# Output projection of an attention and expert layer in three passes over split operands

## The edit

The projection multiplies `h_hi`, `h_lo` with `wo_hi`, `wo_lo` in three passes. ScalarE writes `h_hi` and VectorE `h_lo` for every tile; ScalarE and GpSimd split `wo` in turn 1. `wo` is loaded into the place of the query weights `wq` once these are centred; the attended rows go to the used `x_t` columns of their tile. The rows' transpose moves ahead of the gates, and three staging places remain.

```diff
-STAGES = 4
+STAGES = 3
...
-    wq_c, wo = (sb(n, KT * DIM) for n in ("wq_c", "wo"))
-
-    attn_both = sb("attn_both", 2 * DIM)
-    wq, attn, attn_t = attn_both[:, :], attn_both[:, 0:DIM], attn_both[:, DIM:2 * DIM]
+    wq_c = sb("wq_c", KT * DIM)
+    wo_hi, wo_lo = sb("wo_hi", KT * DIM, F32R), sb("wo_lo", KT * DIM, F32R)
+
+    w_in_full = sb("w_in_full", KT * DIM)
+    wq = wo = w_in_full[:, :]
...
             sp.dma_start(turned[:, 3:9, :], xt_tiles[:, 3:9, :]).then_inc(s["xt2_in"], 16)
-            sp.dma_start(wo[:, :], wot).then_inc(s["wo_in"], 16)
+            sp.wait_ge(s["centred"], 1)
+            sp.dma_start(wo, wot).then_inc(s["wo_in"], 16)
...
             query_scale(0)
             for i in range(TILES):
+                if i == 1:
+                    pool.wait_ge(s["wo_high"], 1)
+                    for kt in range(KT):
+                        pool.tensor_tensor(wo_lo[:, cols(kt)], wo[:, cols(kt)], wo_hi[:, cols(kt)].bitcast(F32),
+                                           ALU.subtract).then_inc(s["wo_low"], 1)
...
             for i in range(TILES):
+                if i == 1:
+                    act.wait_ge(s["wo_in"], 16)
+                    act.activation(wo_hi[:, :], wo, ACT.Copy).then_inc(s["wo_high"], 1)
                 if live(i - 3):
                     normed_rows(i - 3)
...
                     copied(q_hi[:, :], q_b[:, 0:DIM], "q_ps", i + 2, "q_high")
+                if live(i - 1):
+                    copied(h_hi[:, :], a_b[:, 0:DIM], "at_ps", i, "at_out")
                 if live(i - 4):
                     logits(i - 4)
-                if live(i - 1):
-                    copied(attn_t[:, :], a_b[:, 0:DIM], "at_ps", i, "at_out")
...
+            def attended_low(t):
+                dve.wait_ge(s["at_out"], t + 1)
+                tt(h_lo[:, :], a_b[:, 0:DIM], h_hi[:, :].bitcast(F32), ALU.subtract).then_inc(s["at_low"], 1)
...
                     query_low(i + 1)
+                if live(i - 1):
+                    attended_low(i - 1)
+                if live(i + 1):
                     stats_mean(i + 1)
                     stats_variance(i + 1)
...
             placed(before)
+            attended_low(TILES - 1)
             shared_low(4)
...
             def projected(t):
                 if t == 0:
-                    pe.wait_ge(s["wo_in"], 16)
-                pe.wait_ge(s["at_out"], t + 1)
+                    pe.wait_ge(s["wo_low"], KT)
+                pe.wait_ge(s["at_low"], t + 1)
                 for kt in range(KT):
-                    last = mm(a_b[:, 0:DIM], attn_t[:, cols(kt, P)], wo[:, cols(kt)],
-                              start=kt == 0, stop=kt == KT - 1)
+                    last = product(a_b[:, 0:DIM], [v[:, cols(kt, P)] for v in (h_hi, h_lo)],
+                                   [v[:, cols(kt)] for v in (wo_hi, wo_lo)], start=kt == 0, stop=kt == KT - 1)
...
                     queries(i + 1)
+                if live(i - 1):
+                    attn_transposed(i - 1)
                 if live(i - 4):
                     gates(i - 4)
                 pe.wait_ge(s["exped"], 2 * i + 1)
                 probs_transposed(i, 0, 4)
-                if live(i - 1):
-                    attn_transposed(i - 1)
```

More of the change, by code:

```diff
@@ L260, in layer_kernel @@
         "x0_in x1_in x2_in x3_in xt0_in xt1_in xt2_in xt3_in ctx_in wk_in wq_in wv_in wo_in gate_in bias_in "
-        "w_in0 w_in1 w_in2 w_in3 split_hi split_lo "
-        "filled masked pads_done k_ps k_high k_low k_masked head_rows v_ps v_out v_stored v_in0 v_in1 v_done "
+        "w_in0 w_in1 w_in2 split_hi split_lo "
+        "filled masked pads_done k_ps k_high k_low k_masked head_rows v_ps v_out v_stored v_in0 v_in1 v_done wo_high wo_low "
         "mean_ps centred "
         "ln1_step rstd1_done q_ps q_high q_low s_ps maxed peak_ps peak_out shifted exped pt_ps pt_out "
-        "pv_ps inv_done normed at_ps at_out o_ps x1_done ln2_step rstd2_done xn2_done "
+        "pv_ps inv_done normed at_ps at_out at_low o_ps x1_done ln2_step rstd2_done xn2_done "
         "t2_ps t2_out gate_ps tanh_g route_step rank_ps rank_read place_step dest_done "
@@ L458, in _ @@
             act.dma_start(ctx_t, ctxt).then_inc(s["ctx_in"], 16)
-            act.dma_start(wq[:, :], wqt).then_inc(s["wq_in"], 16)
+            act.dma_start(wq, wqt).then_inc(s["wq_in"], 16)
             act.dma_start(wv, wvt).then_inc(s["wv_in"], 16)
@@ L587, in _ @@
             normed_rows(TILES - 2)
-            copied(attn_t[:, :], a_b[:, 0:DIM], "at_ps", TILES, "at_out")
+            copied(h_hi[:, :], a_b[:, 0:DIM], "at_ps", TILES, "at_out")
             logits(TILES - 3)
@@ L663, in divided @@
                 dve.wait_ge(s["inv_done"], t + 1)
-                tt(v3(attn[:, :], HEADS), heads[:, :, 0:HD],
+                tt(v3(x_t[:, cols(t)], HEADS), heads[:, :, 0:HD],
                    row_inv[:, :].unsqueeze(2).to_broadcast([P, HEADS, HD]), ALU.mult).then_inc(s["normed"], 1)
+            def attended_low(t):
+                dve.wait_ge(s["at_out"], t + 1)
+                tt(h_lo[:, :], a_b[:, 0:DIM], h_hi[:, :].bitcast(F32), ALU.subtract).then_inc(s["at_low"], 1)
             def query_low(t):
@@ L760, in _ @@
             dve.wait_ge(s["mean_ps"], 1)
-            tt(v3(wq_c[:, :], KT), v3(wq[:, :], KT), a_b[:, 0:DIM].unsqueeze(1).to_broadcast([P, KT, DIM]),
+            tt(v3(wq_c[:, :], KT), v3(wq, KT), a_b[:, 0:DIM].unsqueeze(1).to_broadcast([P, KT, DIM]),
                ALU.subtract).then_inc(s["centred"], 1)
@@ L1039, in attn_transposed @@
                 need(pe, s["x1_done"], t)
-                transposed(a_b, attn).then_inc(s["at_ps"], 1)
+                transposed(a_b, x_t[:, cols(t)]).then_inc(s["at_ps"], 1)
             def projected(t):
                 if t == 0:
-                    pe.wait_ge(s["wo_in"], 16)
-                pe.wait_ge(s["at_out"], t + 1)
+                    pe.wait_ge(s["wo_low"], KT)
+                pe.wait_ge(s["at_low"], t + 1)
                 for kt in range(KT):
-                    last = mm(a_b[:, 0:DIM], attn_t[:, cols(kt, P)], wo[:, cols(kt)],
-                              start=kt == 0, stop=kt == KT - 1)
+                    last = product(a_b[:, 0:DIM], [v[:, cols(kt, P)] for v in (h_hi, h_lo)],
+                                   [v[:, cols(kt)] for v in (wo_hi, wo_lo)], start=kt == 0, stop=kt == KT - 1)
                 last.then_inc(s["o_ps"], 1)
```

## What the kernel has to compute

```python
x = x + attention(layernorm(x), ctx, w_q, w_k, w_v, w_o)   # ... out @ w_o.T
x = x + moe(layernorm(x))   # top 2 of 8 by sigmoid(x @ gate.T) + bias, and a shared expert
```

## Baseline

| what | value |
|---|---|
| profiled execution | 296.46 us |
| its span | 294.7 us |
| TensorE (PE) busy | 279.6 us, 95% |
| VectorE (DVE) busy | 186.4 us, 63% |
| ScalarE (ACT) busy | 165.9 us, 56% |
| GpSimd (POOL) busy | 141.7 us, 48% |
| chain that ended last | PE 89%, DVE 4%, DMA 3%, ACT 2% |

### Its profile

How to read it: one execution, slowest core, us unless ns; L and a number is a source line. 1 busy time by engine, 2 the same in 40 slices (tenths; PEclk the granted TensorE clock), 3 DMA queues, 4 the chain that set the end, 5 groups by cost and what they waited for, 6 DMA issues and landing times.

```text
span 294.7 us, 6580 instructions
## 1 busy us (share of the span) xinstructions
PE 279.6 (95%) x1994; PEld 245.8 (83%) x1994; DVE 186.4 (63%) x701; ACT 165.9 (56%) x405; POOL 141.7 (48%) x233
## 2 busy tenths in 40 slices
PE   8689999999999999999986899999999999999976
PEld 7478889988888988988774788889988888888865
DVE  1648655556665777767877476666676666653663
ACT  2147887778876665656432245666565555555421
POOL 8103876666668752677670013333333333334270
PEclk9999999999999999999999799999999999999988
DMA  7269733333341020212252313333333333211697
GB/s 234 26 151 388 242 105 105 107 109 93 93 136 36 24 75 1 75 73 95 73 182 98 87 55 111 109 110 102 103 105 110 109 100 103 92 56 53 245 383 246
DMA packets 27356, 35.37 MB, mean 120 GB/s; under 512 B 8155, under 2 KB 18651, under 8 KB 27323
## 3 DMA queue, kind: packets, MB, share of 16 engines
q1 hardware_dynamic: 20288, 24.30, 27.1%
q0 software_dynamic: 3408, 9.41, 9.0%
q10 hardware_dynamic: 3627, 1.25, 1.7%
HBM read 22.07 MB, written 12.87 MB: 119 GB/s over the span
## 4 chain that ended last, share of the span: by engine, by line
PE 89%; DVE 4%; DMA 3%; ACT 2%; issue 1%; SPq 0%; POOL 0%; DVEq 0%; POOLq 0%
PE psum L961 15%; PE psum L963 14%; PE psum L962 14%; PE psum L1031 12%; PE psum L967 9%; PE psum L1020 6%; PE psum L985 6%; PE psum L1047 5%; PE psum L1014 2%; PE psum L1065 2%; DMA value_rows<-hid 1%; PE psum L1094 1%; DMA v_rows<-value_rows 1%; DMA probs<-lists 1%; DVE h_lo L828 1%
## 5 line engine op out<-in xcount | busy, mean ns | idle before, releaser
L443 POOL DMA_INDIRECT results<-probs_t,place x39 | 37.4, 959 | 80.0 <-ACT probs_t L550 80.0
L1031 PEld LDWEIGHTS psum<-vals,probs_t 128*128 128x128 f32 x320 | 38.0, 192 | 3.2 <-issue 2.5
L412 POOL TENSOR_TENSOR w_lo<-w_stage,w_hi 128x256 fp32r<-128x256 f32 x54 | 37.8, 728 | 5.8 <-ACT w_hi L491 5.8
L1031 PE MATMUL psum<-vals,probs_t 128*128 128x51 f32 x320 | 39.8, 274 | 0.4 <-DVE vals L618 0.4
L775 DVE TENSOR_REDUCE row_max<-psum 128x16 f32<-128x1232 f32 x16 | 23.0, 1440 | 26.4 <-PE psum L963 26.4
L828 DVE TENSOR_TENSOR h_lo<-psum,h_hi 128x256 fp32r<-128x256 f32 x55 | 23.3, 424 | 21.2 <-ACT h_hi L466 21.1
L961 PE MATMUL psum<-w_lo,h_hi 128*128 (+1 forms) x110 | 32.2, 292 | 4.7 <-DVE h_lo L828 4.7
L535 ACT ACTIVATE act_s<-psum,share 128x256 f32<-128x256 f32 x39 | 18.5, 475 | 31.8 <-PE psum L963 31.8
L403 POOL DMA_INDIRECT lists<-rows,dest x32 | 31.7, 990 | 9.5 <-issue 7.6
L961 PE MATMUL psum<-w_lo,x_hi 128*128 (+1 forms) x82 | 35.7, 436 | 0.0
L963 PE MATMUL psum<-w_hi,x_hi 128*128 (+1 forms) x82 | 32.4, 395 | 0.0
(11 more groups left out here) (169 smaller groups left out, 677.9 us busy)
## 6 DMA issues: line engine op xcount, KB each, us to landing
w_stage<-in_ffn SPq DMA_DIRECT2D x27, 256.0 KB, 2.8
probs<-lists SPq DMA_DIRECT2D x39, 131.0 KB, 2.1
w_hi<-results SPq DMA_DIRECT2D x6, 512.0 KB, 6.0
out_x<-resid SPq DMA_DIRECT2D x6, 256.0 KB, 3.0
lists<-pad_rows SPq DMA_DIRECT2D x9, 131.0 KB, 2.6
w_hi<-results SPq DMA_DIRECT2D x4, 256.0 KB, 9.5
x_t<-in_xt SPq DMA_DIRECT2D x1, 896.0 KB, 8.7
resid<-in_x SPq DMA_DIRECT2D x1, 896.0 KB, 10.7
```

The lines of the kernel that those rows point to most:

```text
L412: pool.tensor_tensor(w_lo[:, to], w_stage[:, of], w_hi[:, to].bitcast(F32), ALU.subtract).then_inc(s["split_lo"], 1)
L443: pool.indirect_dma_start(results, bass.IndirectOffsetOnAxis(ap=place[:, j:j + 1], axis=0), y_rows[:, cols(par)], None).then_inc(b_out[par ...
L1031: last = mm(o_b[:, head_base(c) * HV:(head_base(c) + VHEADS) * HV], probs_t[:, cols(c, P)], vals[:, cols(batch * CHUNKS + c, VHEADS * HV)] ...
```

## On the chip

Run time went up by 2.3%.

The changed kernel takes 305.3 us (median of 10 runs, 301.75 to 306.97), the kernel before 297.85 us. The ratio is 1.0226, 95% interval [1.0176, 1.0275]. The forecast was 299.5 us in a range of 295.5 to 303 us: the right side, but too little. (Medians are over all runs; ratios leave disturbed runs out.) The profiled execution took 303.87 us with a span of 302.1 us, 7.4 us more than before.

The account below looks back on a forecast made before the run. TensorE was taken to bound the stretch where tiles go through attention. The sum -3.6 + 3.5 + 1.5 + 1.0 gave 2.4 us more, from a kernel between 296.3 and 298.1 us: 299.5 us, range 295.5 to 303 us.

Parts of the forecast that it names:

- Saving, 0.24 us a tile, 3.6 us in all: TensorE's projection: six records in three passes take 0.72 us, not 0.96, saving 0.24 us in some 15 tiles.
- Weights ahead of tile 1's peaks, a stand of 3.5 us: Head of tile 1: ScalarE rounds late-landing output weights before copying peaks, so TensorE stands still for about 3.5 us.
- Nothing gives back afterwards: Tile 1: TensorE's stand of about 3.5 us, waiting for the peaks, is not recovered later.
- Three staging places, 1.5 us: Third weight part arrives late and VectorE's split delays row statistics: 0.2 to 0.3 us lost in six tiles, 1.5 us.
- That the split of the attended rows should mostly hide: The split goes where ScalarE waited 0.42 us for the rows' transpose, so it should mostly hide.
- Last groups, 1 us: Last tile's projection, already waiting 0.67 us, gains a VectorE step, and the order holds back last groups' routing: 1 us.
- Loading the weights early, the way to the other side that was named together with staging that stays ahead: Weights land before tile 1's peaks and staging stays ahead, leaving the 3.6 us saving: 294.5 us; no separate chance given.

## Review

### Why the prediction was right in direction and wrong in size

The main cause: the splits that the three passes need brought new waits into a TensorE-bound loop, in turn 1, at the third weight part of a turn and at the last tiles, and they cost more than the three passes saved. That these waits carry the loss, and not the projection itself, is shown by taking them away: with four staging places, the output weights loaded at about 6 us, their GpSimd split held back behind the value masks, and the last turn's transpose put back, the three-pass projection took 1.0005 [0.9969, 1.004] of the time before, where the change as made took 1.0226 [1.0176, 1.0275]. What each of them costs comes from single profiles. Behind the first waits TensorE's granted clock was half for some microseconds; how far the waits bring that on is not settled.

The forecast was 2.4 us more, and the profile shows 7.4. With the forecast saving spread evenly over the turns and each forecast wait put in its stretch, the stretches between the copies of the tiles' peaks (the row maxima that TensorE needs to shift the scores) compare like this:

| stretch | forecast, us | measured, us |
|---|---|---|
| up to tile 3's peaks | +2.8 | +3.8 |
| tile 3 to 10 | -0.2 | +2.0 |
| tile 10 to 15 | -1.2 | -0.6 |
| tile 15 to the end | +1.0 | +2.1 |

So the steps that failed are several sizes in the sum and one term that it lacked:

- **Saving, 0.24 us a tile, 3.6 us in all: mis-sized.** The turns that end at tiles 11 to 13 went from 7.76 to 7.60 us, so 0.16 us a turn, and those that end at tiles 10 and 14 gained nothing. With four staging places, where no part is late, it took 91.59 us from tile 3's to tile 15's peaks in place of 92.91: 1.3 us in twelve turns, where the forecast has 2.9. The estimate took the experts' spacing of 0.12 us for all six records; the first took 0.20 us to the second and the last 0.21 us to the scores.
- **Weights ahead of tile 1's peaks, a stand of 3.5 us: right mechanism, its length varies.** TensorE stood 1.81 us in the changed kernel's profile and 3.50 us in that of the same kernel with four places; the weights landed 4.9 and 6.1 us after their issue.
- **"Nothing gives back afterwards", the wait counted at its length: the sum had no term for the clock.** Right behind the 1.81 us stand it was 0.50 from 25 to 28 us (16 records where there were 29); with the 3.50 us stand it was 0.50 from 24 to 30 us, from within the stand on. By tile 2 the changed kernel was 3.62 us late, and that this is close to the 3.5 us of the sum is luck: the stand was half as long, and half clock came on top. Summed over windows of 1 us within the span, the part of the clock not granted makes 7.1 us in the changed kernel's profile and 3.4 us before, and nearly all of the difference lies ahead of 29 us. About half of it, near 14.9 to 18 us, lies ahead of the new waits, behind a stand of 1.65 us that every kernel here has and behind which the clock mostly stayed full; whether the change has a part in that half stays open.
- **Three staging places, 1.5 us: right mechanism, too small.** Four places gave 2.7 us back between tile 3's and tile 10's peaks. Three places in the kernel before left turns at 7.76 us although ScalarE waited 0.29 to 0.50 us a turn for the part, and cost 0.37% in all. What made it 0.4 us a turn is both together: a late part delays the exponentials, they delay the rounding of the attended rows, and now a VectorE subtraction still stands between that and the projection. In turn 4 of the changed kernel that subtraction ended at 51.55 us and the projection began at 51.61.
- **That the split of the attended rows should mostly hide** holds with four places (turns of 7.60 us), and fails with three.
- **Last groups, 1 us: too small, and half seen.** The last projection waited 1.13 us in place of 0.67, as foreseen. The transpose ahead of the gates added a wait of 0.91 us in the last turn, not foreseen; with it put back there alone, the kernel with the other three repairs went from 1.0074 [1.0033, 1.0116] to 1.0005 [0.9969, 1.004]. From tile 15's peaks to the end the changed kernel lost 2.1 us.
- **Loading the weights early, the way to the other side that was named together with staging that stays ahead, isn't enough by itself.** With the weights loaded at about 7 us and three staging places the kernel still took 1.0184: a late part still lengthened the turns (56.01 us from tile 3's to tile 10's peaks), and GpSimd's split met VectorE's masks, 1.89 us for three in place of 0.80, a TensorE wait of 1.45 us in place of 0.36, and half clock from 21 to 31 us. With four places as well it took 1.0102, and the turns that end at tiles 1 and 2 took 8.38 and 8.81 us; holding the split back behind the masks gave 0.32 us a mask, a wait of 0.29 us and 7.31 and 7.69 us for these turns. In time that last step shows as 1.0074, which the intervals don't separate from 1.0102.

The Trainium skill, "SBUF — State Buffer", section "Who interferes with whom", states that a VectorE instruction with two SBUF inputs contends with a GpSimd instruction that reads SBUF. The traces agree: a mask of two SBUF operands took 0.86 us beside GpSimd's subtraction and 0.32 us without.

### What to carry to other kernels

In a TensorE-bound loop, don't price a new wait by its length alone: look at the granted clock in single microseconds around it, in more than one profile. A one-time preparation belongs neither at the head of a turn on an engine that the next matmul needs, nor on GpSimd beside VectorE work with two SBUF operands that TensorE is waiting for. Before a staging place is given up, follow one late part through to the next matmul: a slack that swallowed it can be gone with the same change.

### What was not expected of the hardware

TensorE's granted clock fell to 0.50 with stands of 1.36 us (half from about 23.5 to 27 us, 3 us behind the stand), 1.45 us (21 to 31 us), 1.55 us (about 31.5 to 35 us), 1.81 us (25 to 28 us) and 3.50 us (24 to 30 us, from within the stand on), and stayed down for spells that don't follow the stand's length; with a wait of 0.29 us in place of the 1.36 us it stayed full. The length of a stand doesn't decide it: behind a stand of 1.64 to 1.65 us that ends at 12.9 to 14.5 us in all eight profiles, it stayed full in six and fell in two. Mean clocks of runs of one and the same kernel differ too: 0.972 to 0.983 for the changed kernel, where most runs of the kernel before have 0.977 to 0.994, so one profile alone can show an early half-clock stretch or not.
